# Feed-forward in another order, with its first batch prepared inside the attention's last tile

### What is the reference?

```python
def shift_token(t):          # second half of the channels comes from the token before
    t1, t2 = jnp.split(t, 2, axis=-1)
    t2 = jnp.pad(t2, ((0, 0), (1, 0), (0, 0)))[:, :-1]
    return jnp.concatenate([t1, t2], axis=-1)

def _layer(x, wqkv, qs, ksc, wo, lg, lb, w1, b1, w2, b2):
    ...
    x = x + o @ wo                       # attention
    h = shift_token(x)                   # feed-forward
    mu = h.mean(-1, keepdims=True)
    var = h.var(-1, keepdims=True)
    h = (h - mu) / jnp.sqrt(var + 1e-05) * lg + lb
    h = h @ w1 + b1
    a, g = jnp.split(h, 2, axis=-1)
    h = a * jax.nn.gelu(g, approximate=False)
    return x + h @ w2 + b2
```

### What does the change do?

Three things are done:

- The meeting between attention and feed-forward goes; each engine only drains and counts up its semaphore (`leave`). The engines other than SyncE no longer wait for each other there.
- Sequence 0 of the feed-forward is shifted, turned, and its statistics are taken within the last tile of the last `turn`; it is normed behind the last `normalise`, and turned back ahead of the last `out_projection`. GpSimd computes its power between its two last additions.
- In the loop, the transposes of the next sequence come at the head, ahead of the first up-projection, and not behind it; VectorE takes the statistics and the aggregate at once, and shifts the sequence after the next already (`shift_h(it, b, 2)`).

The functions `shift_h`, `statistics`, `aggregate`, `normed`, `turn_h` and `turn_normed` are moved upwards unchanged and are left out here.

```diff
+        def leave(eng, name):
+            eng.drain().then_inc(met[name], 1)
...
 # GpSimd
                 add_y(it_last, NB - 1, 2 * MT - 2)
+                f_rstd_of(l * NB)
                 add_y(it_last, NB - 1, 2 * MT - 1)
-                meet(pool, "pool", l * 3 + 1)
-                with pool.Fori(0, NB) as b:
-                    it = pool.snap(l * NB + b)
...
+                leave(pool, "pool")
+                with pool.Fori(1, NB) as b:
+                    f_rstd_of(pool.snap(l * NB + b))
...
 # ScalarE
                 copy_oT(it_last, ring, MT - 1)
-                meet(act, "act", l * 3 + 1)
+                leave(act, "act")
...
 # VectorE, end of a tile in turn
                             sum_squares(it, m + 1, 1)
+                        else:
+                            dve.memset(f_h[HD:P, 0:1], 0.0).then_inc(f_h_padded.sem, 1)
+                            shift_h(l * NB, 0, 0)
                         scan(2 * m + 1)
+                        if not ahead:
+                            statistics(l * NB, 0)
                         scan_out(2 * m + 1)
+                        if not ahead:
+                            aggregate(l * NB, 0)
...
                 normalise(it_last, MT - 1)
+                normed(l * NB, 0)
                 residual(it_last, NB - 1, MT - 1)
-                meet(dve, "dve", l * 3 + 1)
-                dve.memset(f_h[HD:P, 0:1], 0.0).then_inc(f_h_padded.sem, 1)
+                leave(dve, "dve")
...
-                def ffn(b, it, nxt):
+                def ffn(b, it, nxt, later):
                     if nxt:
-                        shift_h(it, b, 1)
                         statistics(it, 1)
+                        aggregate(it, 1)
+                    if later:
+                        shift_h(it, b, 2)
                     for j in range(FT):
...
-                        if j == 0 and nxt:
-                            aggregate(it, 1)
                         if j == 1 and nxt:
                             normed(it, 1)
...
-                shift_h(it_first, 0, 0)
-                statistics(it_first, 0)
-                aggregate(it_first, 0)
-                normed(it_first, 0)
-                with dve.Fori(0, NB - 1) as b:
-                    ffn(b, dve.snap(l * NB + b), True)
+                shift_h(l * NB, 0, 1)
+                with dve.Fori(0, NB - 2) as b:
+                    ffn(b, dve.snap(l * NB + b), True, True)
                 it_last = l * NB + NB - 1
-                ffn(NB - 1, it_last, False)
+                ffn(NB - 2, it_last - 1, True, False)
+                ffn(NB - 1, it_last, False, False)
...
 # TensorE, end of a tile in turn
                         if ahead:
                             turn_qk(it, m + 1, 1)
+                        else:
+                            pe.wait_ge(f_h_padded.sem, f_h_padded.at(l, 1))
+                            turn_h(l * NB, 0)
                         copied[0] = turn_probs(it, ring, m, 0)
...
                 o_turned = turn_o(it_last, ring, MT - 1)
+                pe.wait_ge(negmax_done.sem, negmax_done.at(it_last, 2 * MT))
+                turn_normed(l * NB, 0)
                 out_projection(it_last, o_turned, MT - 1)
-                meet(pe, "pe", l * 3 + 1)
-                pe.wait_ge(f_h_padded.sem, f_h_padded.at(l, 1))
+                leave(pe, "pe")
...
                 def ffn(b, it, nxt):
+                    if nxt:
+                        turn_h(it, 1)
                     pe.wait_ge(norm_turned_copied.sem, norm_turned_copied.at(it, 1))
                     for j in range(FT):
...
-                        if j == 0 and nxt:
-                            turn_h(it, 1)
...
-                turn_h(it_first, 0)
-                turn_normed(it_first, 0)
```

More of the change, by code:

```diff
@@ L789, in _, with f_rstd_of @@
                 add_y(it_last, NB - 1, 2 * MT - 2)
-                add_y(it_last, NB - 1, 2 * MT - 1)
-                meet(pool, "pool", l * 3 + 1)
-                with pool.Fori(0, NB) as b:
-                    it = pool.snap(l * NB + b)
+                def f_rstd_of(it):
                     wait_alone(pool, aggr_done.sem, aggr_done.at(it, 1))
@@ L798, in _ @@
                     pool.tensor_tensor(f_rstd, f_var, pow_half[:, 0:MT], ALU.pow).then_inc(rstd_done.sem, 1)
+                f_rstd_of(l * NB)
+                add_y(it_last, NB - 1, 2 * MT - 1)
+                leave(pool, "pool")
+                with pool.Fori(1, NB) as b:
+                    f_rstd_of(pool.snap(l * NB + b))
                 meet(pool, "pool", l * 3 + 2)
@@ L1399, in _, with shift_h, statistics, aggregate @@
                     meet(dve, "dve", 3)
+                def shift_h(it, b, n):
+                    dve.wait_ge(f_h_turned.sem, f_h_turned.at(it, n))
+                    dve.tensor_copy(f_h[0:HD], state[0:HD, bass.ds((b + n) * SEQ, SEQ)])
+                    dve.tensor_copy(f_h[HD:P, 1:SEQ], state[HD:P, bass.ds((b + n) * SEQ, SEQ - 1)]).then_inc(f_shifted_ready.sem, 1)
+                def statistics(it, n):
+                    dve.wait_ge(f_h_turned.sem, f_h_turned.at(it, n + 1))
+                    for m in range(MT):
+                        ins = dve.bn_stats(f_stats[:, m], bank[0][:, m * P:(m + 1) * P])
+                    ins.then_inc(stats_done.sem, 1)
+                def aggregate(it, n):
+                    wait_alone(dve, stats_done.sem, stats_done.at(it, n + 1))
+                    for m in range(MT):
+                        ins = dve.bn_aggr(f_mv[:, m], f_stats[:, m])
+                    ins.then_inc(aggr_done.sem, 1)
+                def normed(it, n):
+                    dve.wait_ge(aggr_done.sem, aggr_done.at(it, n + 1))
+                    dve.wait_ge(rstd_done.sem, rstd_done.at(it, n + 1))
+                    dve.wait_ge(norm_turned.sem, norm_turned.at(it, n))
+                    for m in range(MT):
+                        ins = dve.tensor_scalar(f_hn[:, m], bank[0][:, m * P:(m + 1) * P], f_mv[:, m, 0:1], f_rstd[:, m:m + 1], ALU.subtract, ALU.mult)
+                    ins.then_inc(f_normed.sem, 1)
                 def turn(b, it, prev, nxt):
@@ L1513, in ffn @@
                                              op0=ALU.add, op1=ALU.add).then_inc(f_added.sem, 1)
-                it_first = l * NB
-                shift_h(it_first, 0, 0)
-                statistics(it_first, 0)
-                aggregate(it_first, 0)
-                normed(it_first, 0)
-                with dve.Fori(0, NB - 1) as b:
-                    ffn(b, dve.snap(l * NB + b), True)
+                shift_h(l * NB, 0, 1)
+                with dve.Fori(0, NB - 2) as b:
+                    ffn(b, dve.snap(l * NB + b), True, True)
                 it_last = l * NB + NB - 1
-                ffn(NB - 1, it_last, False)
+                ffn(NB - 2, it_last - 1, True, False)
+                ffn(NB - 1, it_last, False, False)
                 meet(dve, "dve", l * 3 + 2)
@@ L2014, in _, with turn_h, turn_normed @@
                 turn_qk(it0, 0, 1)
+                def turn_h(it, n):
+                    pe.wait_ge(f_shifted_ready.sem, f_shifted_ready.at(it, n + 1))
+                    pe.wait_ge(f_normed.sem, f_normed.at(it, n))
+                    for m in range(MT):
+                        ins = pe.transpose(bank[0][:, m * P:(m + 1) * P], f_h[:, m * P:(m + 1) * P], ident[:])
+                    ins.then_inc(f_h_turned.sem, 1)
+                def turn_normed(it, n):
+                    pe.wait_ge(f_normed.sem, f_normed.at(it, n + 1))
+                    pe.wait_ge(norm_turned_copied.sem, norm_turned_copied.at(it, n))
+                    for m in range(MT):
+                        ins = pe.transpose(bank[1][:, m * P:(m + 1) * P], f_hn[:, m], ident[:])
+                    ins.then_inc(norm_turned.sem, 1)
                 def turn(b, it, prev, nxt):
```

### What does the profiler show before the change?

The page is one execution under the profiler, slowest core; times in us unless marked ns, Lnnn a source line. Parts: engine busy times, 40 slices in busy tenths (PEclk is TensorE's granted clock), DMA queues, the critical chain, the costliest instruction groups (busy, mean ns, idle before and its releaser), DMA issues. The chain is left out here.

```text
span 1580.6 us, 31856 instructions
## 1 busy us (share of the span) xinstructions
PE 1458.2 (92%) x10076; PEld 904.4 (57%) x10076; DVE 1236.5 (78%) x2719; ACT 887.1 (56%) x2111; POOL 966.6 (61%) x1021
## 2 busy tenths in 40 slices
PE   4799999999979699999999979899999998899995
PEld 2366666666634256666666644455556566676764
DVE  5699999999946389999999966556666778888864
ACT  3678777787722277877778742323333444344443
POOL 5699999999811379999999931124323454443510
PEclk9899999999979799999999989989999999999998
DMA  5011110110110010111111041000000000000001
GB/s 146 14 25 25 30 29 21 30 23 18 24 55 0 20 32 22 31 23 23 23 30 30 21 120 49 0 1 1 0 0 0 0 1 1 1 1 0 0 1 53
DMA packets 35676, 36.52 MB, mean 23 GB/s; under 512 B 6207, under 2 KB 25750, under 8 KB 35606
## 3 DMA queue, kind: packets, MB, share of 16 engines
q1 hardware_dynamic: 35524, 35.62, 8.9%
q10 hardware_dynamic: 82, 0.02, 0.0%
HBM read 14.66 MB, written 2.10 MB: 11 GB/s over the span
## 5 line engine op out<-in xcount | busy, mean ns | idle before, releaser
L1060 ACT ACTIVATE scratch<-bank,big,scratch 128x128 f32<-128x128 f32 x512 | 229.8, 462 | 35.7 <-DVE big L1409 35.7
L680 POOL TENSOR_TENSOR scratch<-scratch,pow_half 128x8 f32<-128x8 f32 x128 | 212.1, 1657 | 11.6 <-POOL scratch L676 2.0
L982 ACT ACTIVATE scratch<-bank 128x512 f32<-128x512 f32 x192 | 114.9, 599 | 123.3 <-PE bank L1898 103.8
L765 POOL TENSOR_TENSOR big<-big 128x512 f32 (+1 forms) x128 | 163.9, 1281 | 8.5 <-DVE big L1427 8.2
L1227 ACT ACTIVATE scratch<-bank,scratch 128x512 f32<-128x512 f32 x128 | 82.0, 685 | 136.9 <-PE bank L2299 115.4
L1420 DVE TENSOR_TENSOR_SCAN big<-big,bank 128x512 f32<-128x512 f32 x128 | 155.5, 1215 | 2.3
L1893 PE MATMUL bank<-scratch 128*128 128x512 f32 x256 | 141.1, 635 | 15.3 <-DMA scratch<-in_L_ffn_w 8.6
L2299 PEld LDWEIGHTS bank<-scratch 128*128 128x128 f32 x1024 | 124.1, 194 | 29.8 <-issue 23.4
L1956 PE MATMUL bank<-big,scratch 128*128 (+1 forms) x256 | 132.7, 601 | 0.0
L2044 PE MATMUL bank<-big,scratch 128*128 (+1 forms) x256 | 131.2, 595 | 0.0
L2299 PE MATMUL bank<-scratch 128*128 128x128 f32 x1024 | 125.4, 278 | 5.1 <-DVE rot_raw L1786 3.2
(11 more groups left out here) (252 smaller groups left out, 3447.2 us busy)
## 6 DMA issues: line engine op xcount, KB each, us to landing
scratch<-scratch SPq DMA_DIRECT2D x112, 128.0 KB, 2.3
big<-in_L_attn_x SPq DMA_DIRECT2D x16, 256.0 KB, 4.5
scratch<-in_L_attn_W SPq DMA_DIRECT2D x4, 512.0 KB
scratch<-big SPq DMA_DIRECT2D x16, 128.0 KB, 2.2
out<-scratch SPq DMA_DIRECT2D x4, 512.0 KB, 3.2
scratch<-big SPq DMA_DIRECT2D x16, 127.8 KB, 2.3
scratch<-in_L_ffn_wqkv SPq DMA_DIRECT2D x2, 768.0 KB
scratch<-in_L_attn_h_w SPq DMA_DIRECT2D x4, 256.0 KB
```

What stands on the lines that cost most here:

```text
L680: pool.tensor_tensor(rnorm[:, m % 2, h8], sumsq_c[:, h8], pow_half[:, 0:HEADS], ALU.pow).then_inc(rnorm_done.sem, 1)
L765: pool.tensor_tensor(batch(y_all, b), batch(y_all, b), ch[:, s % 2], ALU.add).then_inc(y_added.sem, 1)
L982: ins = act.activation(out_ap, in_ap, ACT.Copy)
L1060: ins = act.activation(probs[:, eo, r], bank[4 + eo][:, r * KEYS:(r + 1) * KEYS], ACT.Exp, scale=rnorm[:, m % 2, HEADS + h:HEADS + h + 1], ...
```

### What were the times without the change?

| | |
|---|---|
| time, median of 3 runs | 1579.92 us (1578.38 to 1580.11) |
| the profiled execution's own time, and its span | 1582.34 us, 1580.6 us |
| TensorE busy | 1458.2 us, 92% |
| VectorE busy | 1236.5 us, 78% |
| GpSimd busy | 966.6 us, 61% |
| ScalarE busy | 887.1 us, 56% |
| mean granted TensorE clock | 0.964 |

### Did it help?

The kernel now needs 1.3% less time.

The changed kernel takes 1558.69 us (median of 4 runs, 1556.9 to 1558.77) against 1579.15 us before (1577.67 to 1580.11): ratio 0.9868, 95% interval 0.9856 to 0.9880. That is 20.5 us less, inside the range that was forecast, and 5 us more than the sum behind it.

A forecast was written before the change was run, and what follows sets the result against it. Latency was taken to bound the seam between attention and feed-forward, and TensorE almost to bound the feed-forward loop. From 1579.9 us, 10.5 for the seam and 5 for the loop were subtracted: 1564.4, predicted 1564, range 1556 to 1571.

The forecast's parts named there:

- What the seam gains by moved work: Between attention and feed-forward: first up-projection 4.3 us sooner, batch 1's transposes (1.1) already done; 5.3 us per layer, 10.5 in both.
- The price paid in the last tile: Attention's last tile: shifted batch's four transposes (1.08 us) and their wait for VectorE's shift make the chain about 1.8 us later.
- The stretch from the end of the output projection to the first up-projection: At the seam: shift and transposes of batch 1 follow the last residual, 2.6 us.
- The clock: At the seam: the low granted clock (0.50) remains and costs what it costs now.
- extra of some 4 us per layer: At the seam: if the clock instead stays high, some 4 us per layer more are gained.
- The loop: Feed-forward loop: norm no longer waits for GpSimd's power; 0.35 us per batch over 14 batches, 5 us.
- The strongest way to slower: First gated product delayed 0.5 us in each of 14 batches, last tile stretched by the meeting's cost: about 1587 us; slower 0.03.

The follow-up runs named there:

- the larger filling: Kernel before with TensorE's idle seam time filled by four products of 128 columns, seven of 384, four of 128, results unread: 1574.69 us against 1578.21 (0.9976).

### Why the prediction came out right, and where its sum was off

The forecast was 1564 us with 1556 to 1571; the measured time is 1558.7 us. The main cause of the gain is the one forecast: the serial preparation of the first batch left the path between attention and feed-forward. With that alone (the loop in its old order) the kernel took 1566.7 us instead of 1579.2, 12.5 us less. The rest is the loop's order: with that alone it took 1571.4, 7.8 us less. 12.5 + 7.8 = 20.3 of the 20.5 us.

- **What the seam gains by moved work: right.** Forecast was a first up-projection 4.3 us sooner per layer, and 5.3 with the next batch's transposes done. To compare at equal clock, TensorE's idle time at the old seam was filled with products that nobody reads, so that both sides ran at 1.00 in layer 0. From the last product of the scan to the next norm's transposes it then took 24.92 us in the old arrangement and 20.14 in the new, in the same order of the loop: 4.8 us, with the meeting's 0.6 in it. The price paid in the last tile was forecast as 1.8 us later transposes of the probabilities and measured as 1.5. That is near by luck in part: the forecast took 1.08 us for the four transposes from a row at the low clock, where they took 0.46 at a clock of 1.00, and left some 0.7 for the wait for the shift, which took 1.00. The stretch from the end of the output projection to the first up-projection was forecast as 2.6 us and measured as 1.96.
- **The clock: the step that failed.** The forecast said "I expect the low clock to remain and to cost what it costs now", and named a high clock only as an extra of some 4 us per layer. The granted clock stayed at 1.00 through both seams, where before it lay at 0.50 from 440 to 455 us and slowed above all the work behind the wait: the first batch took 10.7 and 9.7 us where 8.1 are needed at full clock. Filling the old seam with products that nobody reads, with no other edit, held the clock in the first batches and took 3.5 us off the kernel (ratio 0.9976, 0.9965 to 0.9987). That is the part of the 12.5 us that the forecast's sum lacked: some 9 for moved work in both layers, 3.5 for the clock. The extra of some 4 us per layer was itself too large: measured are 3.5 in both. The Trainium skill says, in "TensorE: Matmul & The Clock Gate", section "What's actually happening", that "the default state is throttled, and activity releases the throttle". The filled seam agrees: with no other change the granted clock was 1.00 at the start of both first batches, where it had been 0.50.
- **The loop: the term was too small.** Forecast were 0.35 us a batch and 5 us in all, from the norm's wait for GpSimd (0.34) and TensorE's wait behind it (0.18). The period fell from 9.56 to 8.98 us, 0.58 a batch, and the reordering alone gave 7.8 us. Starts on TensorE in one batch of each trace show what was missing; no run tests these parts one by one. From the first down-projection products to the norm's transposes behind them it takes 0.26 us less (1.81 for 2.07), which is the forecast's term, sized there at 0.35. Another 0.24 came from the transposes of the next batch: they now stand where TensorE waited for ScalarE's copy of the normed batch, so the last down product, these transposes and the first up-projection part follow each other in 3.01 us where they took 3.25. Of that, 0.09 was the wait itself; why the products also follow each other more closely is open. The last 0.09 came off the wait for the first gated product. In the sum the shortfall is smaller than it looks, since the forecast had put the transposes of each layer's second sequence (1.1 us a layer) with the seam, and in the runs they come with the loop's order. By the parts as they were run, the forecast held some 8.5 us for moved work, 7 for the loop and nothing for the clock; measured were some 9, 7.8 and 3.5.
- **The strongest way to slower did not come, but narrowly.** It held that statistics, aggregate and shift, all done ahead of the first gated product, would delay it by 0.5 us a batch. After the change the shift ends 0.03 us before that product starts, and the Gelu that it needs 0.04. It was the order before that had such a delay: there the product started 0.63 us behind its Gelu, right after the statistics.
- **No meeting: worth nothing that can be measured.** With the meeting put back at its place behind the moved work the kernel took 1555.6 us, not slower than the 1558.7 without it. By its trace the seam is 0.6 us longer per layer, since ScalarE's table load (1.28 us) then waits for the meeting too. The same duration, about 1283 ns, stands in the Trainium skill, "ScalarE: Activation LUTs", section "What ACT_TABLE_LOAD costs".

Still open: the traced execution of before lost more than its typical one (1582.34 us, median 1579.15), and which of its stretches at the low clock were longer than usual can't be seen from one trace. Time goes with the clock from one execution of the unchanged kernel to the next: of 17, the four with a mean granted clock of 0.972 took 1574.0 to 1574.7 us, and the two with 0.964 and 0.966 took 1582.6 and 1582.4. The traced one, at 0.964, lies at the longer end, and by its trace the low clock cost more than 3.5 us at the seams. So the terms of the medians are the ones to go by, and the split of the 12.5 us into 9 and 3.5 carries the interval of the filled seam, 2 to 5.5 us. The low clock also remains elsewhere: in the trace of after the granted clock still lies at 0.50 from 520 to 525 and from 995 to 1015 us, behind each layer's feed-forward.

### What carries over to other kernels?

Between two stages, look first at the chain of work that only the next stage's first batch needs, and at whether its inputs are ready a tile earlier; move that chain, and leave the meeting for last, since it cost nothing measurable here once that chain stood ahead of it. Price a stretch in which TensorE has gaps together with the work behind it: here the next batch ran at the low granted clock for its first 3 to 6 us, and a trial with filler products measures that share by itself. In a loop near TensorE's limit, work whose inputs are ready early belongs in the place where TensorE waits for a copy.

### What did the runs show of the hardware that was not expected?

The clock does not fall at a fixed point of the program. Four kernels have the same instructions up to the end of layer 0's attention. Two of them ran its last output projection near half speed (1.88 us in the kernel before, 1.85 with the new loop alone); in the two that fill the old seam with products nobody reads, all of them behind that projection, it took 1.16, and the clock there was still 1.00. The fall of the kernel before also came ahead of the long idle stretch of the seam: from 431 us up to the output projection at 438.26 TensorE had been idle in pieces of 0.67, 0.86 and 0.69 us only. In layer 1 the larger filling met a clock that had already fallen (0.71 from 925 to 930 us, output projection 1.69 us) and had it back at 1.00 from 930 on, while TensorE did nothing but filling and the transposes. In the changed kernel, TensorE was idle for 1.5 us in one piece and for 37 and 29% of the time from 435 to 440 and from 440 to 445 us, and the clock stayed at 1.00.
